# B's quotient kept in PSUM, the routing maximum as a bias, and B's normalisation on ScalarE

### What is the reference?

```python
x = x + linear_attention(layernorm(x), Wq, Wk, Wv, Wo)     # 16 heads of 8, rope, elu + 1, causal
x = x + softmax_attention(layernorm(x), ctx, ctx, mask)    # 16 heads of 8, no projections
xn = layernorm(x) * ln_scale + ln_bias
probs = softmax(xn @ gate_w.T)                             # 8 experts
tk_probs, tk_idx = top_k(probs, 2)
tk_probs = tk_probs / (sum(tk_probs) + 1e-5)
out = swiglu(layernorm(x), shared) + sum_e w[:, e] * swiglu(layernorm(x), expert e)
x = x + out
```

### Which lines change?

B's quotient (numerator times reciprocal of the denominator) is written over the numerator in PSUM, and the residual add reads it there; the tile `b_y` in SBUF and one semaphore go, and TensorE's next values of B wait for the add and no longer for the product. The gate's constant is kept negated, the logits are negated too, the maximum becomes a minimum, and it goes as the bias of four exponentials (one for each tile of tokens, with scale -1) where one subtraction on VectorE and one exponential stood. The normalisation of B's queries goes from VectorE (4 operations at place 6) to ScalarE (4 operations at place 6, ahead of the copy of the transposed probabilities).

```diff
-            act.copy(gate_sum[:, :], banks[1][:, E:2 * E]).then_inc(S["set_cp"], 1)
+            act.mul(gate_sum[:, :], banks[1][:, E:2 * E], -1.0).then_inc(S["set_cp"], 1)
...
+            def b_norm(h):
+                if since(h, 1):
+                    act.wait_ge(S["b_qT_ps"], h)
+                normalise(h, x_tile(h), b_rs, b_nm, lambda t: b_xn[:, t, :], S["b_rsd"], S["b_xnd"])
...
             def c_exp(c):
-                act.wait_ge(S["c_lg"], c + 1)
-                act.activation(c_p[:, :, :], c_p[:, :, :], ACT.Exp).then_inc(S["c_ex"], 1)
+                act.wait_ge(S["c_ch"], C_STEPS * c + 3)
+                for t in range(GT):
+                    act.activation(c_p[:, t, :], c_p[:, t, :], ACT.Exp, scale=-1.0, bias=c_m[:, t:t + 1]).then_inc(S["c_ex"], 1)
...
                     if k % 2 == 0 and on(a):
                         a_mask(a, j)
+                    if k == 6 and on(h):
+                        b_norm(h)
...
-            def b_norm(h):
-                if since(h, 1):
-                    dve.wait_ge(S["b_qT_ps"], h)
-                dve.wait_ge(S["b_rsd"], h + 1)
-                for t in range(GT):
-                    dve.tensor_scalar(b_xn[:, t, :], x_tile(h)(t), b_mv[:, t, 0:1], b_rs[:, t:t + 1], ALU.subtract, ALU.mult)\
-                        .then_inc(S["b_xnd"], 1)
...
-                dve.tensor_tensor(b_y[:, :, :].rearrange("p t (n e) -> p t n e", e=DH), num[:, :, :, 0:DH],
+                quotient = num[:, :, :, 0:DH]
+                dve.tensor_tensor(quotient, quotient,
                                   b_rec[:, :, :].rearrange("p t (n o) -> p t n o", o=1).to_broadcast([P, 2, H, DH]),
-                                  ALU.mult).then_inc(S["b_yd"], 1)
-                dve.wait_ge(S["b_yd"], 2 * g + m + 1)
-                xs = X[:, bass.ds(g * GT + 2 * m, 2), :]
-                dve.tensor_tensor(xs, xs, b_y[:, :, :], ALU.add).then_inc(S["b_x2"], 1)
+                                  ALU.mult).then_inc(S["b_qt"], 1)
+                dve.wait_ge(S["b_qt"], 2 * g + m + 1)
+                xs = X[:, bass.ds(g * GT + 2 * m, 2), :].rearrange("p t (n e) -> p t n e", e=DH)
+                dve.tensor_tensor(xs, xs, quotient, ALU.add).then_inc(S["b_yd"], 1)
...
                 chain(dve.tensor_tensor(c_p[:, :, :], logits, per_token(c_rs2[:, :]), ALU.mult), 1)
-                chain(dve.tensor_tensor(c_p[:, :, :], c_p[:, :, :], per_expert(gate_sum[:, :]), ALU.add), 2)
-                chain(dve.tensor_reduce(c_m[:, :], c_p[:, :, :], AX, ALU.max), 3)
-                dve.tensor_tensor(c_p[:, :, :], c_p[:, :, :], per_token(c_m[:, :]), ALU.subtract).then_inc(S["c_lg"], 1)
+                chain(dve.tensor_tensor(c_p[:, :, :], per_expert(gate_sum[:, :]), c_p[:, :, :], ALU.subtract), 2)
+                chain(dve.tensor_reduce(c_m[:, :], c_p[:, :, :], AX, ALU.min), 3)
```

More of the change, by code:

```diff
@@ L207, in decoder_block @@
         b_rec = sb("b_rec", [P, 2, R * C])
-        b_y = sb("b_y", [P, 2, D])
         c_stat = sb("c_stat", [P, GT, 6])
@@ L270, in decoder_block @@
             b_st b_ag b_ve b_pw b_rsd b_xnd b_qT_ps b_qcd b_in b_cT_ps b_cTd b_bi b_kb b_cb b_s b_mx b_sb
-            b_e b_eT_ps b_eTd b_av b_rc b_yd b_x2
-            c_st c_ag c_ve c_pw c_rsd c_xf c_cp c_v1 c_v2 c_ve2 c_rsd2 c_xfT_ps c_xfTd c_keep c_lg_ps c_ch c_lg c_ex c_seld
+            b_e b_eT_ps b_eTd b_av b_rc b_qt b_yd
+            c_st c_ag c_ve c_pw c_rsd c_xf c_cp c_v1 c_v2 c_ve2 c_rsd2 c_xfT_ps c_xfTd c_keep c_lg_ps c_ch c_ex c_seld
             c_ps c_posd c_hitd c_atd c_read c_idxd c_tick c_sc0 c_sc1
@@ L542, in a_out_T @@
                 elif on(d):
-                    pe.wait_ge(S["c_lg"], d + 1)
+                    pe.wait_ge(S["c_ch"], C_STEPS * d + 1)
                 for t in range(GT):
@@ L1322, in b_divide @@
                 dve.wait_ge(S["b_rc"], 2 * g + m + 1)
-                dve.tensor_tensor(b_y[:, :, :].rearrange("p t (n e) -> p t n e", e=DH), num[:, :, :, 0:DH],
+                quotient = num[:, :, :, 0:DH]
+                dve.tensor_tensor(quotient, quotient,
                                   b_rec[:, :, :].rearrange("p t (n o) -> p t n o", o=1).to_broadcast([P, 2, H, DH]),
-                                  ALU.mult).then_inc(S["b_yd"], 1)
-                dve.wait_ge(S["b_yd"], 2 * g + m + 1)
-                xs = X[:, bass.ds(g * GT + 2 * m, 2), :]
-                dve.tensor_tensor(xs, xs, b_y[:, :, :], ALU.add).then_inc(S["b_x2"], 1)
+                                  ALU.mult).then_inc(S["b_qt"], 1)
+                dve.wait_ge(S["b_qt"], 2 * g + m + 1)
+                xs = X[:, bass.ds(g * GT + 2 * m, 2), :].rearrange("p t (n e) -> p t n e", e=DH)
+                dve.tensor_tensor(xs, xs, quotient, ALU.add).then_inc(S["b_yd"], 1)
                 if m == 1:
-                    dve.wait_ge(S["b_x2"], 2 * g + 2)
+                    dve.wait_ge(S["b_yd"], 2 * g + 2)
             def c_statistics(c):
@@ L1371, in c_probabilities @@
                 chain = c_chain(d)
-                dve.wait_ge(S["c_ex"], d + 1)
+                dve.wait_ge(S["c_ex"], GT * d + GT)
                 chain(dve.tensor_reduce(c_m[:, :], c_p[:, :, :], AX, ALU.add), 4)
@@ L1507, in step @@
                         a_feature(f, odd)
-                    if k == 6 and on(h):
-                        b_norm(h)
                     if k == 6 and on(b):
```

### What does the profiler show before the change?

How to read it: one execution, slowest core, us unless ns; L and a number is a source line. 1 busy time by engine, 2 the same in 40 slices (tenths; PEclk the granted TensorE clock), 3 DMA queues, 4 the chain that set the end, 5 groups by cost and what they waited for, 6 DMA issues and landing times.

```text
span 986.7 us, 26402 instructions
## 1 busy us (share of the span) xinstructions
PE 833.5 (84%) x9293; PEld 697.1 (71%) x9293; DVE 745.5 (76%) x1980; ACT 586.9 (59%) x1116; POOL 581.9 (59%) x657
## 2 busy tenths in 40 slices
PE   4779999898889988988988987688989999999910
PEld 3567778677777776776776766477878998999910
DVE  2246888988988889889889899765956777777645
ACT  3565777677675766766776565454326666666600
POOL 4365455866767668658668566543734666666620
PEclk8798999999997999989999999778999999999965
DMA  9010011012011011110210120040111333333269
GB/s 248 24 45 24 23 45 45 24 55 56 23 55 55 23 50 35 50 44 24 61 49 24 55 61 20 20 150 24 45 41 55 95 89 88 94 89 92 71 204 313
DMA packets 92412, 66.24 MB, mean 67 GB/s; under 512 B 8943, under 2 KB 84472, under 8 KB 92288
## 3 DMA queue, kind: packets, MB, share of 16 engines
q1 hardware_dynamic: 75424, 43.46, 16.1%
q0 software_dynamic: 8416, 16.93, 5.1%
q10 hardware_dynamic: 8448, 4.20, 1.4%
HBM read 42.44 MB, written 22.56 MB: 66 GB/s over the span
## 4 chain that ended last, share of the span: by engine, by line
PE 45%; DVE 33%; issue 9%; ACT 6%; POOL 3%; DMA 3%; SPq 1%; POOLq 0%; ACTq 0%
PE pair_x L779 6%; PE bank L797 6%; DVE X L1328 4%; DVE mx L1310 4%; PE pair_y L779 3%; DVE b_xn L1294 3%; PE bank L534 3%; DVE Ex L1314 3%; PE pair_x L609 3%; PE bank L696 2%; PE pair_y L595 2%; DMA Kblk<-mixed 2%; PE pair_x L684 2%; PE pair_y L684 2%; DVE c_t L1375 2%
## 5 line engine op out<-in xcount | busy, mean ns | idle before, releaser
L1208 POOL DMA_INDIRECT mixed<-f_y,f_x x135 | 131.0, 971 | 90.3 <-issue 61.9
L1130 POOL DMA_INDIRECT routed<-c_row,c_idx x128 | 137.8, 1077 | 40.8 <-issue 40.8
L1087 POOL TENSOR_TENSOR Qblk<-qT,con 128x512 f32<-128x512 f32 x64 | 67.2, 1055 | 68.6 <-DVE qT L1262 68.3
L609 PE MATMUL pair_x<-con,Ex 128*128 128x128 f32 x512 | 75.6, 295 | 25.2 <-ACT Am L893 23.7
L609 PEld LDWEIGHTS pair_x<-con,Ex 128*128 128x128 f32 x512 | 60.3, 151 | 47.3 <-issue 44.0
L925 ACT COPY ExT<-pair_x 128x1024 f32<-128x1024 f32 x64 | 64.7, 1012 | 45.5 <-PE pair_x L609 45.1
L797 PEld LDWEIGHTS bank<-Qblk,Am 128*128 128x128 f32 x540 | 79.5, 190 | 13.7 <-issue 2.5
L1310 DVE TENSOR_REDUCE mx<-pair_y 128x16 f32<-128x1024 f32 x64 | 78.2, 1221 | 9.1 <-PE pair_y L595 8.1
L626 PEld LDWEIGHTS bank<-Cblk,ExT 128*64 128x64 f32 x2048 | 65.9, 139 | 26.6 <-issue 18.1
L919 ACT ACTIVATE Ex<-Ex 128x1024 f32<-128x1024 f32 x64 | 67.2, 1051 | 27.9 <-DVE Ex L1314 27.9
L797 PE MATMUL bank<-Qblk,Am 128*128 x540 | 82.3, 275 | 0.2 <-DVE Am L1565 0.2
(11 more groups left out here) (213 smaller groups left out, 2240.2 us busy)
## 6 DMA issues: line engine op xcount, KB each, us to landing
f_x<-routed SPq DMA_DIRECT2D x135, 65.0 KB, 1.8
ctxD<-in_ctx SPq DMA_DIRECT2D x32, 256.0 KB, 4.0
ctxP<-in_ctx SPq DMA_DIRECT2D x16, 256.0 KB, 2.6
maskB<-in_mask_BxS_if SPq DMA_DIRECT2D x16, 256.0 KB, 4.3
Cblk<-mixed SPq DMA_DIRECT2D x16, 256.0 KB, 5.8
Kblk<-mixed SPq DMA_DIRECT2D x16, 256.0 KB, 6.0
block_out<-X ACTq DMA_DIRECT2D x16, 256.0 KB, 5.8
mixed<-f_y,f_x POOLq DMA_INDIRECT x135, 2.3
```

The lines of the kernel that those rows point to most:

```text
L609: ins = pe.transpose(banks[s][:, rp * P:(rp + 1) * P], Ex[:, j % 2, rp // 2, s, rp % 2 * 2:rp % 2 * 2 + 2, :] .rearrange("p r n -> p (r n) ...
L1087: return pool.tensor_tensor(dst[:, j, :, :, :], both.to_broadcast([P, 2, RH, T]), rows, ALU.mult)
L1130: pool.indirect_dma_start(routed[:, :], bass.IndirectOffsetOnAxis(ap=c_idx[:, par, t, n:n + 1], axis=0), c_row[:, par, t, n, :], None, bou ...
L1208: pool.indirect_dma_start(mixed[:, :], bass.IndirectOffsetOnAxis(ap=f_x[:, u, D + 1:D + 2].bitcast(I32), axis=0), f_y[:, u, :], None, boun ...
```

### How fast was the old version?

| | |
|---|---|
| time before, median of 3 runs | 987.55 us (987.28 to 988.12) |
| the profiled execution | 988.91 us, span 986.7 us |
| TensorE matmul busy | 833.5 us (84%) |
| TensorE weight loads | 697.1 us (71%) |
| VectorE busy | 745.5 us (76%) |
| ScalarE busy | 586.9 us (59%) |
| GpSimd busy | 581.9 us (59%) |
| mean granted TensorE clock | 0.923 |

### What did the forecast say?

The prediction took VectorE to set the pace, with TensorE not far below; 3.5 to 4.5 us in each of 13 turns (45 to 58 us) plus 2 to 5 us draining gave about 55 us: 933 us, between 912 and 960.

### Faster or slower?

Run time went down by 4.6%.

The kernel after took 942.96 us (median of 8 runs, 940.68 to 946.39), the kernel before, on the same chip, 987.91 us (8 runs, 986.62 to 990.43). The ratio is 0.9542, with a 95% interval of 0.9524 to 0.9559: faster by 45 us, where 55 us were forecast.

The account below looks back on a forecast made before the run.

Parts of the forecast that it names:

- the saving in a turn, 3.5 to 4.5 us: Pipelined stage of the attention blocks: each turn with all stages in flight shortens by 3.5 to 4.5 us.
- Both long operations: On VectorE, routing-maximum subtraction (2.37 us) and B's residual add (3.44 us): all-SBUF, ending with GpSimd; add from PSUM about 0.42 us.
- VectorE sets the pace: Pipelined attention stage: VectorE, busy 33.84 us of a 39 us turn, bounds it; TensorE, busy 34.66 us, is the floor.
- the 6.85 us: VectorE time freed a turn: subtraction 2.37, residual add 3.02, B's query normalisation 1.46 us; not all expected to count.
- GpSimd's own queue sets this path: Behind B's residual add, GpSimd waited only 1.97 us for statistics; with VectorE further ahead, GpSimd's queue limits the path.
- 13 turns: Turns with all stages in flight, by which the saving was multiplied, giving 45 to 58 us.
- A further 1 to 2 us a turn: TensorE behind its 2.43 us gap: the fallen clock costs 1 to 2 us more, expected back in part.
- the strongest way to a slower kernel: Another all-SBUF VectorE operation falls under GpSimd's, ScalarE holds TensorE: 0.5 us a turn worse, about 994 us; chance slower 0.03.
- The further fear: ScalarE, with 1.6 us more before emptying the transposed probabilities, holds TensorE and its clock down; part of the 994 us case.
- 2 to 5 us in the draining turns: Draining turns of the attention pipeline: 2 to 5 us saved beyond the 45 to 58 us of the full turns.

### Why was the prediction right, and where it was wrong?

The prediction was 933 us with a range of 912 to 960 us, faster with chance 0.94. The time was 942.96 us against 987.91 us. The direction held, and so did the mechanism of two of the three parts; the gain was 45 us, not 55 us. Two terms of the sum were too large: the saving in a turn, 3.5 to 4.5 us, of which the work gives 3.16 us, and the number of such turns, 13, where the traces have ten.

**The main cause.** A turn of the attention pipeline, taken from one `qT` product of VectorE (the last step of A's rotation) to the next, went from 37.91 to 34.60 us (medians of ten turns in each trace). Two pieces of its serial path fell. Between the end of GpSimd's rotation products and the start of GpSimd's power for C's normalisation 1.97 us became 0.19 us, since B's residual add no longer waits for GpSimd; over ten turns 17.8 us. And the time that VectorE needs from the `qT` product to the operation that lets GpSimd's scatters of the turn begin fell from 4.46 to 3.08 us, since B's normalisation left it; over ten turns 13.8 us. A further 4.1 us of these ten turns lie in the piece that ends with the next `qT` product: about what two turns of the kernel before, those with the lowest granted clock, had lost there. The turns ahead brought 5.4 us and what follows 0.8 us: 42 us between the two profiled executions, of the 45 us between the medians. With the quotient in PSUM alone the kernel took 964.38 us, with the normalisation on ScalarE alone 965.81 us, and with the routing maximum as a bias alone 984.45 us, all beside 987.61 us: 23.2, 21.8 and 3.2 us. They sum to 48 us, close to the 45 us of all three together.

**Both long operations have all operands in SBUF and ended when GpSimd did: right.** The add of 256 columns went from 3.44 to 0.42 us when one operand moved to PSUM. The Trainium skill says in "SBUF — State Buffer", "Who interferes with whom", that a VectorE instruction with two SBUF inputs contends with a GpSimd instruction that reads SBUF, and that the order of issue decides which of the two blocks. The traces agree that it waits (3.44 us against 0.42 us); they don't show that order, and the wait lasted longer than one GpSimd instruction. Before the change the add began at 418.34 us, ahead of the first of three products in a row, and ended at 421.78 us, behind the last, which ended at 421.48 us:

```profile
418.43 1.06 POOL L1087 TENSOR_TENSOR Qblk<-qT,con 128x512 f32<-128x512 f32 x1
...
419.43 2.05 POOL L1115 TENSOR_TENSOR phi<-qk,con 128x512 f32<-128x512 f32 x2
```

Nor did each GpSimd instruction that reads SBUF block: B's statistics' add, with both operands in SBUF, took 0.16 us under a power of 1.01 us.

**"VectorE sets the pace": wrong as a rule for the whole turn, and this mis-sized the sum.** Half of a turn belongs to GpSimd: from its first operation behind VectorE's release to the end of its rotation products it worked for 18.65 us, with pauses of 0.7 us at most, and this was the same to 0.02 us in the kernels before and after and with each part alone. What VectorE saves inside that stretch it spends waiting for the same end. So the routing maximum's subtraction, 2.37 us a turn on VectorE and the second largest term of the 6.85 us, was worth nothing in nine full turns of ten: with it alone gone the turn stayed at 37.91 us, the product of the routing probabilities behind it took 2.59 us instead of 1.16 us, the statistics' add of A 1.02 us instead of 0.16 us, and the residual add its 3.44 us as before. One more product of 1.05 us on GpSimd, set inside this stretch of the kernel after, gave 955.15 us; set where GpSimd stands idle, it gave 942.92 us on the same chip, so the place alone made 12.2 us. Without the product the kernel had taken 942.96 us.

**GpSimd waited only 1.97 us, and once VectorE is ahead by more, GpSimd's own queue sets this path: right.** Of the 3.02 us that the add lost, 1.78 us counted. This held the right cap, but the sum went by 3.5 to 4.5 us a turn where cap and normalisation give 1.78 + 1.38 = 3.16 us. The terms to take were those two and nothing for the subtraction, with the clock's share added behind.

**13 turns: too many.** The traces have ten turns with all stages in flight between one `qT` product and the next. They became 35.7 us shorter together, 3.57 us each on the mean with the clock's share in it, where the prediction summed 45 to 58 us. The two fuller turns of the filling, ahead of them, gained only 0.6 and 1.1 us.

**A further 1 to 2 us a turn, lost at the fallen clock, come back in part: right in kind, small in the median turn.** Before, behind TensorE's gap of 2.43 us, the granted clock fell from 1.00 (400 to 426 us) to 0.50 (426 to 430 us), and eight matmuls took 1.92 us in place of 1.03 us:

```profile
428.02 1.92 PE L595 MATMUL pair_y<-Kblk,KQ 64*128 64x256 f32 x8
```

In most turns TensorE had slack enough to hide it, as also with the quotient in PSUM alone, where a turn with a fallen clock took 35.93 us and the next, at 1.00, 35.95 us. In the kernel before, the piece from the last routing operation to the next `qT` product was 3.18 us in the median against 3.07 us after. In two turns of ten it wasn't hidden: they were 40.65 and 39.03 us long, with that piece at 5.99 and 4.37 us and a mean granted clock of 0.87 and 0.91, where the others had 0.95 or 0.96. After, the gap is 0.37 us and the clock 1.00 over the turn. The page "TensorE: Matmul & The Clock Gate" of the Trainium skill, "The HAM clock gate", has two states of the clock, 1.2 and 2.4 GHz, with the lower taken when idle; the windows of 0.50 and 1.00 agree.

**The waits that came back: the strongest way to a slower kernel happened in part and cost little.** The prediction feared that other VectorE operations with operands in SBUF would come under GpSimd's. They did, in each turn: the product of the routing probabilities took 2.58 us, the statistics' adds of C and A 1.39 and 1.03 us. But the first and A's add lie inside GpSimd's stretch, and C's add ends with it. The further fear, that ScalarE with 1.64 us more would hold TensorE, didn't show: TensorE's gaps shrank to 0.55 and 0.37 us.

**2 to 5 us in the draining turns: wrong place.** What followed the full turns brought 0.8 us. The filling turns brought 5.4 us: one of them went from 31.0 to 26.5 us with the normalisation moved, while the mean granted clock in it went from 0.89 to 1.00. Clock and work were not separated there. With the statistics' add changed to its one-tensor form in the kernel after, the same turn had a clock of 0.94 and took 28.0 us, which points to the clock for a part of it.

**Left open.** In the profiled execution with the normalisation alone the turn was only 0.38 us shorter, since the clock fell behind TensorE's gap in each turn and the piece that ends with the next `qT` product took 4.25 us. Two other executions of that kernel, 11 to 12 us faster, had a mean clock of 0.940 in place of 0.918, which fits turns without that delay, but only one execution has a timeline. How much of the 21.8 us of this part is work and how much clock therefore stays open, and so does whether the sum of the three parts, 48 us, meets the 45 us by more than chance.

### What carries over to other kernels?

Before freed time is summed, cut one turn into the pieces of its serial path and find the stretch that another engine's queue fills almost without a pause. Time freed inside it comes back as waiting at its end; only what lies before its start or behind its end counts, and behind it only up to the wait that the other engine shows. On a short VectorE operation that takes microseconds, read GpSimd's timeline beside it: if it ends where a run of GpSimd products on SBUF ends, an operand in PSUM takes the wait away, but the next operation on SBUF alone may take it over. And count the full turns in the trace before a saving is multiplied by them.

### What did the hardware show that I had not expected?

- A VectorE operation on four columns took up to 2.23 us beside GpSimd's products (the longest of C's statistics' adds after), and the one-tensor form of it waited as long as the two-tensor form: means of 994 and 978 ns, with 0.16 us where GpSimd's products don't run.
- The long waits of the full turns began ahead of the GpSimd product that they seem to be for. The routing probabilities' product began at 381.05 us, under the issue of a scatter (380.54 to 381.51 us), and GpSimd's next product at 381.53 us. By shape it would have ended at 381.24 us, but it ended at 383.63 us. In eight more of the ten turns it began 0.47 to 0.48 us ahead as well. Whether the scatter's issue or the product queued behind it held VectorE, no run here tells.
- The wait goes the other way too. A scatter's issue on GpSimd took 0.98 us, and the next, under VectorE's rotation product of 1.22 us with all operands in SBUF, 1.94 us. In at least nine of the ten full turns of each trace, before and after, the issue under this product took 1.84 to 1.96 us, while VectorE's subtraction of the same size with one operand in PSUM left the issues under it at 0.97 to 1.23 us. No run isolates this. After, GpSimd and then VectorE:

```profile
386.32 0.98 POOL L1137 DMA_INDIRECT routed<-c_row,c_idx  x1 [0.30 <-issue]
387.61 1.94 POOL L1137 DMA_INDIRECT routed<-c_row,c_idx  x1 [0.30 <-issue]
```

```profile
387.48 1.22 DVE L1258 TENSOR_TENSOR rot<-qk,con 128x1024 f32<-128x1024 f32 x1
```
